# Softmax rows scaled on GpSimd before the transposes, in place of reciprocals spread over partitions by TensorE

## What was changed

The exponentials are multiplied in place by the reciprocals of their sums (one scalar per partition, that is per query) on GpSimd, before they are transposed. The spreading transposes, their copy, and the multiplication of O are gone; O is copied out of PSUM by ScalarE.

```diff
 TensorE
             def scores_bottom(i, pair):
-                if i and pair == 0:
-                    pe.wait_ge(rz_out, i)
...
             def transposes(i, h):
                 k = QPG * i + h
-                pe.wait_ge(exp_done, k + 1)
+                pe.wait_ge(e_scaled, 2 * k + 2)
...
-            def inverse_sums(i):
-                pe.wait_ge(rsum_done, i + 1)
-                for k in range(2 * QPG):
-                    m = pe.transpose(rz_ps[:, k * P:(k + 1) * P], rsum[:, i % 2, k:k + 1].broadcast_to((P, P)), ident[:])
-                m.then_inc(rz_ready, 1)
...
                     transposes(j, 3)
-                if i < NG:
-                    inverse_sums(i)
 ScalarE
-            def rz_copy(i):
-                act.wait_ge(rz_ready, i + 1)
-                if i >= 2:
-                    act.wait_ge(o_done, 2 * (i - 1))
-                act.activation(rz_sb[:, i % 2, :], rz_ps, ACT.Copy).then_inc(rz_out, 1)
+            def copy_out(i, pair):
+                act.wait_ge(pv_done, QPG * i + 2 * pair + 2)
+                if i:
+                    act.wait_ge(proj_done, 2 * (i - 1) + pair + 1)
+                act.activation(o_sb[:, 2 * pair:2 * pair + 2, :].rearrange("p h s -> p (h s)"), o_ps,
+                               ACT.Copy).then_inc(o_done, 1)
...
                     scan_decay(1)
+                if j >= 0:
+                    copy_out(j, 0)
                 if s > 1 and 2 * s < TILES:
                     scan_decay(2 * s)
...
                     pt_copy(j, 3)
-                if i < NG:
-                    rz_copy(i)
                 phases(tail_at(ACT_TAIL, s, "b"))
+                if j >= 0:
+                    copy_out(j, 1)
 VectorE
-            def normalise_out(i, pair):
-                dve.wait_ge(pv_done, QPG * i + 2 * pair + 2)
-                dve.wait_ge(rz_out, i + 1)
-                if i:
-                    dve.wait_ge(proj_done, 2 * (i - 1) + pair + 1)
-                dve.tensor_tensor(o_sb[:, 2 * pair:2 * pair + 2, :].rearrange("p h s -> p (h s)"), o_ps,
-                                  rz_sb[:, i % 2, pair * 512:(pair + 1) * 512], ALU.mult).then_inc(o_done, 1)
...
-                if j >= 0:
-                    normalise_out(j, 0)
                 if i < NG:
                     invert_sums(i)
...
                 phases(tail_at(DVE_TAIL, s, "b"))
-                if j >= 1:
-                    normalise_out(j, 1)
 GpSimd
+            def scale_rows(i):
+                pool.wait_ge(rsum_done, i + 1)
+                for h in range(QPG):
+                    for n, cols in enumerate((slice(0, P), slice(P, 3 * P))):
+                        e = e_sb[:, i % 2, h, cols]
+                        pool.tensor_scalar(e, e, rsum[:, i % 2, 2 * h + n:2 * h + n + 1], 1.0, ALU.mult,
+                                           ALU.mult).then_inc(e_scaled, 1)
...
+            pool.wait_ge(a_exp, 1)
+            pool.tensor_scalar(a_mat[:], a_mat[:], -1.0, 1.0, ALU.mult, ALU.mult).then_inc(a_done, 1)
+            scale_rows(0)
             pool.wait_ge(x_rest_loaded, 16)
             pool.tensor_scalar(xT_hi[:, :, S:], xT_f[:, :, S:], 1.0, 1.0, ALU.mult, ALU.mult).then_inc(x_rest_hi, 1)
-            pool.wait_ge(a_exp, 1)
-            pool.tensor_scalar(a_mat[:], a_mat[:], -1.0, 1.0, ALU.mult, ALU.mult).then_inc(a_done, 1)
...
                 if s:
                     accumulate(2 * s - 2)
+                if 0 < s < NG:
+                    scale_rows(s)
                 phases(tail_at(POOL_TAIL, s, "a"))
                 if s:
                     accumulate(2 * s - 1)
```

More of the change, by code:

```diff
@@ L102, in decoder_kernel @@
         pt_sb = sb("pt_sb", [P, 2, 3 * P])
-        rz_sb = sb("rz_sb", [P, 2, QPG * S])
         o_sb = sb("o_sb", [P, QPG, S])
@@ L171, in decoder_kernel @@
         s_bot = [s_ps[:, 1 + n, :].rearrange("p (h t) -> p h t", h=2) for n in range(2)]
-        rz_ps = s_ps[:, 1:3, :].rearrange("p c n -> p (c n)")
         in_ps = [pt_ps, t_ps, o_ps, proj_ps]
@@ L199, in decoder_kernel @@
         scores_ready, max_done, exp_done = sem("scores_ready"), sem("max_done"), sem("exp_done")
-        rsum_done, rz_ready, rz_out = sem("rsum_done"), sem("rz_ready"), sem("rz_out")
+        rsum_done, e_scaled = sem("rsum_done"), sem("e_scaled")
         pt_ready, pt_out, pv_done, o_done = sem("pt_ready"), sem("pt_out"), sem("pv_done"), sem("o_done")
```

## The computation

```python
def attention(x, weight_qkv, weight_proj):       # 4 groups of 4 heads, D = 128, all f32
    qkv = einsum('bsh,ph->bsp', x, weight_qkv)   # split into q (4 heads), k, v of each group
    scores = einsum('bsgqd,btgd->bgqst', q, k) / sqrt(128)
    attn = softmax(where(causal, scores, min))
    out = einsum('bgqst,btgd->bsgqd', attn, v)
    return einsum('bse,he->bsh', out, weight_proj)

x = layernorm(x + attention(x, ...))             # norm 1
x = layernorm(x + mamba(ctx, gate=x, ...))       # norm 2: scan over 256 tokens, 16 states, 256 channels
x = layernorm(x + relu(x @ W_up.T) @ W_down.T + sum(softmax(top2(x @ W_gate.T))) * (x @ W_expert))
```

## The kernel as it stood

| | before |
|---|---|
| median time | 344.59 us |
| the profiled execution: time, span of the trace | 344.44 us, 342.6 us |
| TensorE busy | 301.1 us (88%) |
| VectorE busy | 265.4 us (77%) |
| ScalarE busy | 224.5 us (66%) |
| GpSimd busy | 73.0 us (21%) |
| mean granted TensorE clock | 0.96 |

### Profiler output for the unedited kernel

The page is one execution under the profiler, slowest core; times in us unless marked ns, Lnnn a source line. Parts: engine busy times, 40 slices in busy tenths (PEclk is TensorE's granted clock), DMA queues, the critical chain, the costliest instruction groups (busy, mean ns, idle before and its releaser), DMA issues.

```text
span 342.6 us, 5506 instructions
## 1 busy us (share of the span) xinstructions
PE 301.1 (88%) x1978; PEld 256.4 (75%) x1978; DVE 265.4 (77%) x332; ACT 224.5 (66%) x588; POOL 73.0 (21%) x99
## 2 busy tenths in 40 slices
PE   4987797999979979999999899999998998982481
PEld 3746476788868868898989798989887997771450
DVE  0693999976896999987759999868599999868112
ACT  2678966968855769785656887866578879224101
POOL 1375141101010331311104412100034121104101
PEclk9999989999989999999999999999999999998567
DMA  7979006666445143855551537565516293360100
GB/s 247 356 248 324 23 12 218 146 157 152 96 122 124 61 108 56 208 122 125 126 122 61 125 51 194 112 167 123 125 40 145 33 241 67 61 122 0 33 0 31
DMA packets 17707, 41.86 MB, mean 122 GB/s; under 512 B 3208, under 2 KB 8848, under 8 KB 17680
## 3 DMA queue, kind: packets, MB, share of 16 engines
q1 hardware_dynamic: 13648, 26.82, 23.9%
q0 software_dynamic: 4032, 14.68, 23.7%
HBM read 25.64 MB, written 1.18 MB: 78 GB/s over the span
## 4 chain that ended last, share of the span: by engine, by line
PE 43%; DVE 10%; ACT 3%; issue 3%; POOL 3%; ACTq 0%; DVEq 0%; POOLq 0%
PE proj_ps L421 9%; PE o_ps L401 5%; PE s_ps L377 3%; PE pt_ps L389 3%; PE t_ps L487 3%; PE t_ps L469 3%; PE w_ps L300 3%; PE w_ps L302 3%; PE w_ps L301 3%; PE s_ps L365 2%; PE o_ps L402 2%; PE s_ps L408 2%; DVE wqkv_f L849 2%; DVE wqkv_f L841 1%; DVE stats L876 1%
## 5 line engine op out<-in xcount | busy, mean ns | idle before, releaser
L849 DVE TENSOR_TENSOR_SCAN wqkv_f<-wqkv_f 128x1024 f32<-128x1024 f32 x32 | 72.4, 2264 | 0.3
L421 PE MATMUL proj_ps<-wp_f,o_sb 128*128 128x256 f32 x256 | 61.4, 383 | 1.2 <-DVE o_sb L829 1.2
L1073 POOL DMA_DIRECT2D y_sb<-wqkv_f x28 | 24.5, 877 | 169.6 <-DVE wqkv_f L858 123.7
L639 ACT ACTIVATE wqkv_f<-dt,a_mat 128x255 f32<-128x255 f32 x128 | 54.1, 501 | 5.7 <-DVE wqkv_f L1015 2.9
L421 PEld LDWEIGHTS proj_ps<-wp_f,o_sb 128*128 128x128 f32 x256 | 46.7, 193 | 7.0 <-DVE o_sb L829 1.7
L604 ACT ACTIVATE e_sb<-s_ps,negmax 128x128 f32<-128x128 f32 x64 | 22.7, 367 | 34.4 <-DVE negmax L818 34.4
L401 PE MATMUL o_ps<-pt_sb,kv_sb 128*128 128x256 f32 x128 | 39.4, 390 | 4.7 <-ACT pt_sb L618 4.7
L300 PE MATMUL w_ps<-xT_hi,wqkv_hi 128*128 128x256 f16 x150 | 41.2, 275 | 0.6 <-ACT q_sb L587 0.3
L301 PE MATMUL w_ps<-xT_lo,wqkv_hi 128*128 128x256 f16 x150 | 41.2, 275 | 0.0
L302 PE MATMUL w_ps<-xT_hi,wqkv_lo 128*128 128x256 f16 x150 | 41.2, 275 | 0.0
L829 DVE TENSOR_TENSOR o_sb<-o_ps,rz_sb 128x512 f32<-128x512 f32 x32 | 22.0, 687 | 24.5 <-PE o_ps L402 24.2
(11 more groups left out here) (139 smaller groups left out, 557.4 us busy)
## 6 DMA issues: line engine op xcount, KB each, us to landing
y_sb<-wqkv_f POOLq DMA_DIRECT2D x28, 512.0 KB, 6.0
b_row<-bc_rows SPq DMA_DIRECT2D x16, 512.0 KB, 5.8
c_row<-bc_rows SPq DMA_DIRECT2D x16, 512.0 KB, 4.3
wp_f<-in_wpT SPq DMA_DIRECT2D x1, 2048.0 KB, 13.5
wqkv_f<-in_wqkvT SPq DMA_DIRECT2D x1, 1536.0 KB, 8.0
resid<-in_x SPq DMA_DIRECT2D x1, 1024.0 KB, 5.2
out_y<-res SPq DMA_DIRECT2D x4, 256.0 KB, 3.2
wqkv_f<-in_wqkvT SPq DMA_DIRECT2D x1, 768.0 KB, 6.7
```

The costliest lines, as they stand in the source:

```text
L421: m = pe.matmul(proj_ps[:, a * HID:(a + 1) * HID], o_sb[:, h, a * P:(a + 1) * P], wp_f[:, g * QPG + h, :], start=g == h == a == 0, stop=g ...
L639: e = act.activation(decay[:, t % 2, at + 1:at + S], dt[:, j, b * S + 1:(b + 1) * S], ACT.Exp, scale=a_mat[:, j, 2 * m + n:2 * m + n + 1])
L849: dve.tensor_tensor_scan(h_st[:, t % 2, :], decay[:, t % 2, :], drive[:, t % 2, :], 0.0, ALU.mult, ALU.add).then_inc(scan_done, 1)
```

## A guess before measuring

TensorE was taken to set the pace in mid-run, busy for all of 50 us. 344.6 - 12.5 (transposes) + 15 (late norms) + 1 (later exponentials) gave about 348; predicted 347.5 us, range 338 to 357.

## Measured

New time over old: 1.078, so slower.

The changed kernel takes 369.65 us (median of 5 runs, 367.6 to 370.92) against 343.28 us for the kernel before in the same session: a ratio of 1.078, 95% interval 1.074 to 1.083. It is clearly slower, and above the forecast range of 338 to 357 us. The profiled executions have spans of 342.6 and 365.8 us, so 23.2 of the 26.4 us lost can be followed in the traces.

A forecast was written before the change was run, and what follows sets the result against it.

The forecast's parts named there:

- this order: On GpSimd in steps 5, 9 and 13, the first layer norm's factors stand behind the scaling; 15 us lost in all.
- the stall: A two-column GpSimd multiplication took 1.66 us, ending with VectorE's scan, so the added scaling won't run undisturbed.
- The 3 us forecast for the eight scalings undisturbed: GpSimd, per group: four times (0.3 + 0.45) gives 3 us, estimated from a cast of 128 columns.
- The 5 to 6 us forecast beside VectorE's work: GpSimd, per group: 5 to 6 us from the reciprocals to the last scaled row, hidden in most steps.
- about 12 to 13 us that lie on the path: TensorE: removing eight spreading transposes per group, about 0.9 us each group over sixteen groups, saves this much.
- VectorE loses two multiplications of O: VectorE, per group: two multiplications fewer, said to end no wait that matters; no term in the sum.
- ScalarE starts about 5 us later: Step 9: factors ready near 193.5, so ScalarE's norm, its later copies and the P times V product move about 5 us.
- the term of 15 us: Steps 5, 9 and 13: three times 5 us lost through the late first layer norm.
- The copies of O on ScalarE: ScalarE, per group: one copy of 1024 columns traded for two of 512, said to end no wait that matters.
- the credit: The 12.5 us subtracted in the sum for the spreading transposes taken off TensorE.
- the rest: The remaining term of the sum: 1 us or so lost for later exponentials.
- The strongest way to a slower kernel: Scaling stalls behind nearly every VectorE instruction, three norms come 8 us late, some first transposes wait: 356 us.

## Afterwards

### Why the prediction was wrong

The prediction forecast 347.5 us and no clear change; measured were 369.65 us, a ratio of 1.078 (1.074 to 1.083).

**The main cause of the outcome.** The kernel works through 16 steps, one for each pair of a sequence and a group of heads. In steps 5, 9 and 13 GpSimd, which works through its program in order, had to scale eight blocks of exponentials before it computed the factors of the first layer norm. ScalarE waited for the factors, its copies behind that wait came late, and TensorE stood for 7.97 us in step 9 (1.05 us before), then ran at half clock for over 3 us. These three places (step 4 taken with step 5) made 19.9 of the 23.2 us between the two traces. With the factors put ahead of the scaling and nothing else changed, the kernel took 352.7 us in place of 369.65 us: 17 us came back, and about 10 us of loss were left. With the eight multiplications added to the old kernel as idle work, it took 383.1 us.

**What held.** The prediction named this order, the three steps and the chain from the reciprocals to the P times V product. It also read off the stall, a GpSimd multiplication of two columns that took 1.66 us and ended with VectorE's scan. The 3 us forecast for the eight scalings undisturbed were 3.23 us in step 0, where VectorE was idle beside them. The 5 to 6 us forecast beside VectorE's work were 6.18 us in step 9 and as much in ten other steps, but 10.2 to 11.2 us in steps 1, 4, 5 and 15.

**The step that failed most: "about 12 to 13 us that lie on the path".** The eight transposes that spread the reciprocals, taken off TensorE, were said to be worth 0.9 us in nearly every group, since TensorE was busy for 50 of 50 us in mid-run. With one transpose in place of eight the old kernel got only 3.7 us faster (340.0 against 343.75 us), where seven eighths of 12.5 us would be 11. Six of its steps got 0.55 to 0.77 us shorter, but in steps 9 and 13 TensorE waited 1.82 us where it had waited 1.05, and the stretch from step 15 on took 2.1 us more, at a lower clock. With the whole change made but no scaling at all, it took 348.6 us against 342.6 us: not a gain but a loss of 6 us. In the changed kernel the 0.87 us did appear in steps 8 and 12; the eight steps without a first norm gave 1.3 us together. In step 11 TensorE reached the next product that depends on ScalarE earlier, and waited, where it had not before (TensorE in the timeline of the changed kernel):

```profile
235.78 1.06 PE L469 MATMUL t_ps<-gate_w,sp 128*128 128x8 f32 x8 [0.66 <-ACT sp L674]
```

The copy it waits for had even moved back by 0.6 us, from 11.37 to 11.99 us into the step, because the copy of O now stands ahead of it on ScalarE. In the steps behind a norm the lower clock took the gain: step 10 had a mean granted clock of 0.93 (1.00 before).

**That VectorE loses two multiplications of O, and that these end no wait that matters, was counted as nothing; that was wrong.** The first of them, which reads one operand from PSUM, stood between two long VectorE instructions that read two operands from SBUF, and gave GpSimd the stretch in which it computed two of the four factor instructions. Without it the norm started 1.64 us later, even with no scaling (15.10 in place of 13.46 us into step 9), and as late with the factors first and the scaling behind them (15.09 us). With the factors first and a plain copy of O on VectorE at that place it started at 13.47 us again, and steps 9 and 13 fell from 20.6 to 18.3 us, as long as before the change. The page "SBUF — State Buffer" of the Trainium skill, section "Who interferes with whom", states that a VectorE instruction with two SBUF inputs contends with a GpSimd instruction that reads SBUF, and that one with at most one SBUF input does not, outside the modes in which VectorE uses both of its ports. The traces agree: a GpSimd instruction of two columns took 2.24 us beside the scan, and 0.19 us beside the multiplication that reads O from PSUM. By that rule an instruction less on VectorE can be a cost to GpSimd.

**"ScalarE starts about 5 us later" was too small.** It was 6.0 us in steps 9 and 13. In step 5 it was 10.4 us (126.00 - 102.83 against 118.02 - 105.23), because VectorE works there on the softplus as well, and the eight scalings took 10.19 us beside five long instructions in a row. The length of steps 4 and 5 together grew only by 6.4 us, as step 4 was shorter. So the term of 15 us measured 19.9 us.

**What was left out.** The copies of O on ScalarE were counted as nothing too. In step 1 the first one stood behind exponentials that wait for VectorE, and TensorE waited 5.79 us; steps 0 to 2 together lost 1.6 us. The stretch from step 15 on lost 2.9 us, at a mean granted clock of 0.80 (0.84 before); what made it was not separated.

In the terms of the sum: 344.6 - 12.5 + 15 + 1 was forecast. The traces have -1.3 (the eight steps without a first norm, 3, 6, 7, 8, 10, 11, 12 and 14), +19.9, +1.6 and +2.9. So the credit was 11.2 us too large, the norms 4.9 us too cheap, and the rest 3.5 us too small. The strongest way to a slower kernel that the prediction gave, norms 8 us late and 356 us, was nearer: its three times 8 us were more than the 19.9 us measured, but it kept the credit of 12.5 us.

**What stays open.** With the norm's factors first and the first copy of O back on VectorE, steps 4 to 14 together were 2.5 us shorter than before, but the kernel took 351.3 us: the factors of the second norm stood behind the scaling of step 14 and the last of them beside a scan of VectorE (2.19 us), TensorE stood 3.72 us, and the clock was low for some 10 us. Whether another order of GpSimd's program would keep the gain is not shown. Nor is it shown how the 10 us that are left with the factors first divide up. With no scaling at all the kernel took 348.6 us, 4 us less, with intervals that overlap.

### What to carry to other kernels

An engine with a busy share of 21% is not free: what counts is what stands behind the new work in its program, and whether that is waited for. Put short instructions that another engine waits for ahead of long ones that nobody needs until the next step.

A busy share of 100% in a stretch doesn't make every instruction there worth its duration. Look for the next wait of that engine: if the engine that ends it doesn't get faster too, the saved time turns into that wait.

Before an instruction is taken off VectorE, see what GpSimd does beside it: if it is one that reads PSUM, standing between two that read both operands from SBUF, it may be the time in which GpSimd runs unhindered.

### What the runs showed of the hardware

- GpSimd's multiplication by one scalar per partition, f32 in place, took 0.364 us at the shortest and 0.473 us in the median of both sizes (128 and 256 columns), and up to 3.38 us (in step 5, beside the scan). With VectorE idle beside them, four of each size took 3.23 us. The smaller one had the higher mean (128 columns 0.978 us, 256 columns 0.820 us): it was the stall, not the size, that set the mean. By form:

```profile
L1058 POOL TENSOR_SCALAR e_sb<-e_sb,rsum 128x128 f32<-128x128 f32 x64 | 62.6, 978 | 37.9 <-DVE rsum L813 37.6
L1058 POOL TENSOR_SCALAR e_sb<-e_sb,rsum 128x256 f32<-128x256 f32 x64 | 52.4, 820 | 0.0
```

- VectorE hardly paid for it: its scan had a mean of 2.264 us before and 2.294 us after, though GpSimd's busy time had gone from 73 to 177 us.
- A pause of TensorE costs more than its length. After 7.97 us of waiting the two products took 1.22 us in place of 0.60 us; in another kernel the granted clock was 0.66 in the stretch of 8 us in which a wait of 3.72 us ended, and 0.70 in the next 8 us. The page "TensorE: Matmul & The Clock Gate" of the Trainium skill, Part 1, describes a clock gate that is released by activity and closes without it; these rows agree.
